# The first cross-attention's scores: stacks of one pair of heads, built through DRAM

## What was changed

A stack is now built for one pair of heads: 32 rows four times, the keys' high and low parts twice over, against the queries' high part (first two) and low part (last two). One matmul for each 512 columns then gives all four products, where two were needed. To lay the rows out, ScalarE and VectorE write the high and low part of a piece of keys (128 partitions x 512) to SBUF; SyncE stores it to DRAM, and four loads for each two pairs bring the rows back, 32 partitions each. ScalarE (even pairs) and GpSimd (odd pairs) copy them into the matmul's type. Queries make the same way through DRAM, once for the store and once a batch for the load. Four slots hold the rows of four pairs. The order of pieces in a batch changes (the keys' second chunk has its first half projected a batch ahead, and three pieces come before the first scores), the context gets two buffers and is loaded between two groups of row loads, the second low part of the context goes from GpSimd to VectorE, and the order of GpSimd's work is changed.

```diff
-Q_BANKS, FIRST_BANKS = (2, 3, 5, 6), (4, 7)
-KEYS_AT, VALUES_AT, NEXT_KEYS_AT = (0, 2), (1, 3, 5, 7), (4, 6)
+Q_BANKS, FIRST_BANKS = (2, 3), (4, 7, 5)
+KEYS_AT, VALUES_AT = 0, (1, 2, 5, 6)
+NEXT_KEYS_AT, NEXT_KEYS = (3, 4, 7), ((0, 0), (0, 1), (1, 0))
+KEY_SLOTS, KEY_PAIRS, COPIES, LAID_OUT, AT_ONCE = 4, D // PAIR_W, 4, 3, 3
...
-        k_stack = sb("phase", "k_stack", [P, STACKS, KEYS], F32R)
+        k_split = [sb("phase", f"k_split{k}", [P, 2, KEYS // 2], F32R) for k in range(2)]
+        k_rows = sb("phase", "k_rows", [P, KEY_SLOTS, KEYS])
+        k_pair = [sb("phase", f"k_pair{k}", [P, KEYS], F32R) for k in range(KEY_SLOTS)]
         V = sb("phase", "V", [P, KC, D])
+        q_split = nc.alloc_sbuf_tensor_at("q_split", [P, 2, DC, TOK], F32R, offset=place["phase"])
         probs = [sb("phase", f"probs{k}", [P, KEYS]) for k in range(2)]
         probsT = [sb("phase", f"probsT{k}", [P, KC, PAIRS, P]) for k in range(DC)]
-        q_part = [sb("phase", f"q_{n}", [P, STACKS, TOK], F32R) for n in ("hi", "lo")]
-        q_stack = [sb("phase", f"q_stack_{n}", [P, STACKS, 4, S], F32R) for n in ("hi", "lo")]
+        heads_of = sb("phase", "heads_of", [P, 2])
+        wq_c = sb("phase", "wq_c", [P, DC, D])
+        bq_c = sb("phase", "bq_c", [P, DC])
+        q_rows = sb("phase", "q_rows", [P, KEY_PAIRS, S])
+        q_pair = sb("phase", "q_pair", [P, KEY_PAIRS, 2, S], F32R)
...
+        q_parts = nc.dram_tensor("q_parts", (2, D, TOK), F32, kind="Internal").ap()
+        k_parts = nc.dram_tensor("k_parts", (DC, 2, P, KEYS), F32, kind="Internal").ap()
...
+        def copied(b, i):
+            return (odd_ready if i % 2 else even_ready), COPIES * b + (i // 2 + 1)
...
-            with sp.Fori(0, B - 1) as n:
-                sp.wait_ge(ctx_lo_ready, DC * n + DC)
-                sp.dma_start(ctx_raw[:], d["ctxT"][bass.ds(n + 1, 1)].rearrange("a p c n -> p (a c) n")).then_inc(ctx_loaded, 16)
+            def load_queries(b):
+                for z in range(4):
+                    sp.dma_start(q_rows[PAIR_W * z:PAIR_W * (z + 1)],
+                                 q_parts[z // 2, :, b * S:(b + 1) * S].rearrange("(r q) s -> q r s", q=PAIR_W)).then_inc(q_landed, 16)
+            def store_keys(piece, n, c, half):
+                sp.wait_ge(piece_taken, piece)
+                sp.dma_start(k_parts[c][:, :, half * 512:(half + 1) * 512].rearrange("h p n -> p h n"), k_split[(2 * c + half) % 2][:].bitcast(F32))\
+                    .then_inc(k_stored, 16)
+                sp.wait_ge(k_stored, 16 * n)
+            def load_keys(b, c, g):
+                i = PAIRS * c + 2 * g
+                if b or c:
+                    for of in range(2):
+                        sp.wait_ge(*copied(b if c else b - 1, (i + PAIRS) % 8 + of))
+                for z in range(4):
+                    sp.dma_start(k_rows[PAIR_W * z:PAIR_W * (z + 1), 2 * g:2 * g + 2, :],
+                                 k_parts[c, z % 2, 2 * PAIR_W * g:2 * PAIR_W * (g + 1), :].rearrange("(r q) n -> q r n", q=PAIR_W))\
+                        .then_inc(k_landed[g], 16)
+            def load_context(b):
+                sp.wait_ge(ctx_loaded, 16 * b)
+                if b > 1:
+                    sp.wait_ge(proj_done, piece_at(b - 2, VALUES_AT[-1]))
+                sp.dma_start(ctx_raw[b % 2][:], d["ctxT"][b]).then_inc(ctx_loaded, 16)
+            for c in range(DC):
+                sp.wait_ge(q_lo_ready, c + 1)
+                sp.dma_start(q_parts[:, c * P:(c + 1) * P, :].rearrange("h p n -> p h n"), q_split[:, :, c, :].bitcast(F32)).then_inc(q_stored, 16)
+            for half in range(2):
+                store_keys(half + 1, half + 1, 0, half)
+            sp.wait_ge(q_stored, 16 * DC)
+            load_queries(0)
+            load_keys(0, 0, 0)
+            load_keys(0, 0, 1)
+            load_context(1)
+            store_keys(3, 3, 1, 0)
+            for b in range(B):
+                store_keys(piece_at(b, KEYS_AT), 4 * b + 4, 1, 1)
+                load_keys(b, 1, 0)
+                if b < B - 1:
+                    sp.wait_ge(heads_ready, STACKS * b + STACKS)
+                    load_queries(b + 1)
+                load_keys(b, 1, 1)
+                if b < B - 1:
+                    for half in range(2):
+                        store_keys(piece_at(b, NEXT_KEYS_AT[half]), 4 * b + (5 + half), 0, half)
+                    load_keys(b + 1, 0, 0)
+                    if b < B - 2:
+                        load_context(b + 2)
+                    load_keys(b + 1, 0, 1)
+                    store_keys(piece_at(b, NEXT_KEYS_AT[2]), 4 * b + 7, 1, 0)
...
-            def split_heads(b):
-                for g in range(STACKS):
-                    pool.wait_ge(q_lo_ready, g + 1)
-                    if not (isinstance(b, int) and b == 0):
-                        pool.wait_ge(scores_done, 8 * b + (2 * g - 6))
-                    for q, to in zip(q_part, q_stack):
-                        last = nc.gpsimd.tensor_tensor(
-                            to[:, g], over(q[:, g, bass.ds(b * S, S)], 4, 1).bitcast(F32), over(part(table, TABLE, "quad"), S, 2),
-                            ALU.mult)
-                    last.then_inc(heads_ready, 1)
+            def split_heads(b, g):
+                if g == 0:
+                    pool.wait_ge(q_landed, 64 * b + 64)
+                if b:
+                    pool.wait_ge(scores_done, 8 * b + (2 * g - 6))
+                nc.gpsimd.tensor_tensor(
+                    q_pair[:, 2 * g:2 * g + 2], over(q_rows[:, 2 * g:2 * g + 2, :], 2, 2),
+                    over(over(heads_of[:], S, 2), 2, 1), ALU.mult).then_inc(heads_ready, 1)
+            def key_rows(b, i):
+                pool.wait_ge(k_landed[i % KEY_SLOTS // 2], 128 * b + (128 if i >= KEY_SLOTS else 64))
+                if b or i >= KEY_SLOTS:
+                    pool.wait_ge(scores_done, 8 * b + (i - 3))
+                nc.gpsimd.tensor_copy(k_pair[i % KEY_SLOTS][:], k_rows[:, i % KEY_SLOTS, :]).then_inc(odd_ready, 1)
...
-            context_low(0, 0, range(1))
-            split_heads(0)
+            context_low(0, 0)
+            for g in range(STACKS):
+                split_heads(0, g)
             taps_parts = filter_taps()
+            key_rows(0, 1)
+            key_rows(0, 3)
             next(taps_parts)
-            context_low(1, 1)
-            diagonals(0, 0)
-            split_heads(1)
-            next(taps_parts)
-            for b in range(1, B - 1):
-                diagonals(b - 1, 1)
-                next(taps_parts)
+            for b in range(B - 1):
+                if b:
+                    diagonals(b - 1, 1)
                 context_low(b + 1, (b + 1) % 2)
+                if b:
+                    key_rows(b, 3)
+                key_rows(b, 5)
+                if b:
+                    next(taps_parts)
                 diagonals(b, 0)
-                split_heads(b + 1)
+                key_rows(b, 7)
+                for g in range(STACKS - 1):
+                    split_heads(b + 1, g)
+                key_rows(b + 1, 1)
+                split_heads(b + 1, STACKS - 1)
+                if not b:
+                    next(taps_parts)
             diagonals(B - 2, 1)
+            for i in (3, 5, 7):
+                key_rows(B - 1, i)
...
-            def context_high(b, k):
-                act.wait_ge(ctx_loaded, 16 * b + 16)
-                for c in range(DC):
-                    nc.scalar.activation(ctx_hi[k][:, c, :], ctx_raw[:, c, :], ACT.Copy).then_inc(ctx_hi_ready, 1)
-            def key_piece(piece, c, half, bank=4):
+            def context_high(b, k, c):
+                if c == 0:
+                    act.wait_ge(ctx_loaded, 16 * b + 16)
+                nc.scalar.activation(ctx_hi[k][:, c, :], ctx_raw[k][:, c, :], ACT.Copy).then_inc(ctx_hi_ready, 1)
+            def key_rows(b, i):
+                act.wait_ge(k_landed[i % KEY_SLOTS // 2], 128 * b + (128 if i >= KEY_SLOTS else 64))
+                if i >= KEY_SLOTS or not (isinstance(b, int) and b == 0):
+                    act.wait_ge(scores_done, 8 * b + (i - 3))
+                nc.scalar.activation(k_pair[i % KEY_SLOTS][:], k_rows[:, i % KEY_SLOTS, :], ACT.Copy).then_inc(even_ready, 1)
+            def key_piece(piece, n, c, half, bank=4):
                 act.wait_ge(proj_done, piece)
-                for g in range(2):
-                    at = slice(64 * g, 64 * g + 64)
-                    nc.scalar.activation(k_stack[at, DC * c + g, half * 512:(half + 1) * 512], pb(bank)[at, :], ACT.Identity,
-                                         bias=part(first, FIRST, "bk")[at, c:c + 1]).then_inc(k_hi_ready, 1)
+                if not isinstance(n, int) or n > 2:
+                    act.wait_ge(k_stored, 16 * (n - 2))
+                nc.scalar.activation(k_split[(2 * c + half) % 2][:, 0, :], pb(bank), ACT.Identity,
+                                     bias=part(first, FIRST, "bk")[:, c:c + 1]).then_inc(k_hi_ready, 1)
             def batch(b, par, last):
```

(137 more changed lines are left out.)

37 lines of the change are left out of this document (26 added, 11 removed).

## The computation

```python
x = x + xattn(layernorm(x), ctx_1024, ctx_1024, w_q, w_k, w_v, w_o, b_q, b_k, b_v, b_o)

def xattn(query, key, value, ...):          # 16 heads of 16 columns
    q = split_heads(query @ w_q.T + b_q)    # 8 x 16 x 64 x 16
    k = split_heads(key @ w_k.T + b_k)      # 8 x 16 x 1024 x 16
    v = split_heads(value @ w_v.T + b_v)
    scores = einsum('bhqd,bhkd->bhqk', q, k) / 4
    return softmax(scores) @ v, heads joined, @ w_o.T + b_o
```

## Where the time went without the edit

| | us |
|---|---|
| median of 3 runs | 819.68 |
| lowest, highest | 814.38, 821.44 |
| the profiled execution | 821.22 |
| its span | 819.4 |
| PE busy (share) | 724.2 (88%) |
| DVE busy | 585.1 (71%) |
| ACT busy | 417.9 (51%) |
| POOL busy | 430.4 (53%) |
| mean granted TensorE clock | 0.96 |

### Profiler output for the unedited kernel

The page is one execution under the profiler, slowest core; times in us unless marked ns, Lnnn a source line. Parts: engine busy times, 40 slices in busy tenths (PEclk is TensorE's granted clock), DMA queues, the critical chain, the costliest instruction groups (busy, mean ns, idle before and its releaser), DMA issues.

```text
span 819.4 us, 14674 instructions
## 1 busy us (share of the span) xinstructions
PE 724.2 (88%) x5252; PEld 564.8 (69%) x5252; DVE 585.1 (71%) x1210; ACT 417.9 (51%) x777; POOL 430.4 (53%) x417
## 2 busy tenths in 40 slices
PE   7899999999999997599999999998997666776886
PEld 3677777877777776599999999984463222222576
DVE  4887877877877856217777777625463999999585
ACT  4656656557574532156666666532337644432331
POOL 5646424455353523647777778465121879864120
PEclk9999999999999996799999999999999789989999
DMA  8101011010102069589988988987533800001000
GB/s 341 64 5 53 2 52 51 0 51 0 52 0 104 1 259 400 210 319 325 420 326 337 339 327 339 368 324 290 206 111 105 333 0 0 1 0 38 1 0 27
DMA packets 21225, 126.60 MB, mean 155 GB/s; under 512 B 2304, under 2 KB 6800, under 8 KB 13872
## 3 DMA queue, kind: packets, MB, share of 16 engines
q1 hardware_dynamic: 18288, 118.00, 37.8%
q0 software_dynamic: 2880, 7.87, 2.5%
HBM read 115.04 MB, written 10.81 MB: 154 GB/s over the span
## 4 chain that ended last, share of the span: by engine, by line
PE 56%; DVE 17%; POOL 10%; issue 8%; ACT 5%; DMA 2%; another core or an unknown queue 0%; DVEq 0%; SPq 0%; ACTq 0%; POOLq 0%; PEldq 0%
PE banks L1854 51%; DVE banks L1760 6%; PE banks L1921 4%; DVE k_stack L1324 3%; POOL inject L924 3%; POOL y_rows L878 2%; ACT k_stack L982 1%; DVE negmax_raw L1376 1%; ACT ctx_hi L974 1%; DMA first<-in_first 1%; POOL f_lo L944 1%; DMA y_slots<-y_tile 1%; POOL rstd L622 1%; DVE shown L1770 1%; PE banks L2089 1%
## 5 line engine op out<-in xcount | busy, mean ns | idle before, releaser
L1854 PE MATMUL banks<-xT,raw 128*128 128x128 f32 x992 | 152.5, 277 | 0.7 <-DVE xT L1582 0.6
L1854 PEld LDWEIGHTS banks<-xT,raw 128*128 128x128 f32 x992 | 136.0, 193 | 4.0 <-issue 1.7
L858 POOL TENSOR_TENSOR w_lo<-raw,w_hi 128x1024 fp32r<-128x1024 f32 x48 | 113.2, 2378 | 2.0 <-ACT w_hi L1067 1.0
L1854 PE MATMUL banks<-shown,table 128*128 128x512 f32 x128 | 72.3, 695 | 42.2 <-DVE shown L1770 35.5
L995 ACT ACTIVATE probs<-banks,negmax 128x1024 f32<-128x1024 f32 x64 | 71.4, 1116 | 58.6 <-DVE negmax L1379 57.9
L924 POOL TENSOR_TENSOR inject<-BCbc,drive 128x1024 f32<-128x1024 f32 x32 | 75.0, 2351 | 36.3 <-DVE banks L1760 21.0
L1098 ACT ACTIVATE banks<-banks,later 128x128 f32<-128x128 f32 x192 | 65.1, 339 | 53.5 <-PE banks L1854 52.3
L1376 DVE TENSOR_REDUCE negmax_raw<-banks 128x1 f32<-128x1024 f32 x64 | 77.9, 1218 | 19.3 <-PE banks L1854 19.2
L1854 PEld LDWEIGHTS banks<-shown,table 128*128 128x128 f32 x128 | 24.6, 212 | 86.5 <-DVE shown L1770 67.7
L1588 DVE CAST mid_hi<-banks 128x128 fp32r<-128x128 f32 x192 | 55.3, 288 | 33.2 <-ACT banks L1098 30.9
L1760 DVE TENSOR_TENSOR_SCAN banks<-banks,inject 128x1024 f32<-128x1024 f32 x32 | 73.2, 2288 | 3.3 <-POOL inject L924 3.3
(11 more groups left out here) (315 smaller groups left out, 1758.0 us busy)
## 6 DMA issues: line engine op xcount, KB each, us to landing
raw<-in_w SPq DMA_DIRECT2D x31, 2048.0 KB, 8.8
ctx_raw<-in_ctxT SPq DMA_DIRECT2D x8, 1024.0 KB, 4.8
ctxT<-in_ctxT SPq DMA_DIRECT2D x4, 2048.0 KB, 10.5
ctxN<-in_ctxN SPq DMA_DIRECT2D x4, 2048.0 KB, 12.7
BCbc<-bc_rows SPq DMA_DIRECT2D x6, 1024.0 KB, 14.0
x_slots<-zero SPq DMA_DIRECT2D x1, 3968.0 KB, 12.0
y_slots<-y_tile POOLq DMA_DIRECT2D x28, 128.0 KB, 6.9
wf<-in_w SPq DMA_DIRECT2D x9, 384.0 KB, 6.0
```

The source lines that it names most:

```text
L858: nc.gpsimd.tensor_tensor(w2_lo[i % WB][:, cols], raw[i % WB][:, EW // 2:][:, cols], w2_hi[i % 2][:, cols].bitcast(F32), ALU.subtract).the ...
L1854: return nc.tensor.matmul(o, lhsT, rhs, start=start, stop=stop)
```

## Forecast, written ahead of the run

The prediction took TensorE to bound the first attention before and after the change. Its terms summed as 819.7 - 29 (score matmuls) + 8 (stalls) + 4 (start) = 803 us; it predicted 804 us, range 790 to 824.

## On the chip

Change in run time: +5.4%.

The kernel became slower: 861.04 us median (857.74 to 867.30) against 816.63 us in the runs beside it, a ratio of 1.0539 with a 95% interval of 1.0508 to 1.0571. The profiled execution has a span of 861.8 us.

The account below looks back on a forecast made before the run.

Parts of the forecast that it names:

- The saving, 29 us for half of the score matmuls: First attention, TensorE: two matmuls of 512 columns a pair instead of four save 0.45 us a pair, 29 us over 64 pairs.
- the shorter key pieces: First attention, VectorE: key pieces fall from eight to four a batch; four took 3.06 us, paying for the 2.53 us context part.
- The stalls, 8 us, one a batch: First attention: SyncE's serial stores and loads, close to 30 us a batch, cause stalls of about 1 us a batch, 8 in all.
- the 341 GB/s of the program's first slice: DMA in the first attention: the rate assumed for five 1 MB loads a batch, 3 us each.
- The rival, a serial DMA chain of 36 us a batch and 838 us: First attention: the DMA chain needs 36 us a batch, not 30; every batch waits, about 838 us; slower by over 1%: 0.18.
- The start, 4 us net: Before the first scores: some 8 us later, half made good by pieces projected ahead and the shorter query projection, 4 us net.
- VectorE's 25 us: First attention: VectorE, busy 25.07 of 32 us before, was to stay near 25 of the new 30.2 us a batch.

## Afterwards

### Why the prediction was wrong

The forecast was 804 us, faster, in a range from 790 to 824 us; measured were 861 us. The main cause of the loss is that the keys' way through DRAM, not TensorE, sets the pace of the first attention after the change; the second cause is that GpSimd's new order holds up the last batch. As it is, the changed kernel took 861.0 us (1.0539 of the kernel before), and with GpSimd's order mended 847.2 us (1.0344). With the DRAM way shortened as well (row loads over 128 partitions, not waiting for a store, and reading the context in place of the keys, so that only the time counts) it took 807.6 us (0.9844): the way through DRAM as it was built cost some 40 us, the order some 14. The kernel before with the same two savings, half of the score matmuls and shorter key pieces, and no way through DRAM (for its time alone, too) took 790.9 us (0.9603).

Against the forecast (2.6 us less in each batch, 4 us more at the start) the miss is shared by three parts of about the same size: some 22 us in batches 2 to 7, 20 us in the start with batch 1, and 20 us in batch 8.

- *The saving, 29 us for half of the score matmuls.* Its size was right for two savings together and not for the one named. The kernel before with half of the products and no other edit gave a ratio of 0.9941, 5 us, because TensorE then waited for the bank of the key projections. Together with key pieces taken in one instruction an engine instead of two they gave 0.9603, some 32 us, and a batch of 29.6 us against 34.0. The prediction had counted the shorter key pieces as relief for VectorE alone; in truth they are on TensorE's path, through the bank. That the change brings both savings at once was luck for this term.
- *The stalls, 8 us, one a batch.* This is the step that failed. The prediction priced a store and a load at 3.7 + 4.8 = 8.5 us from loads of the kernel before, set them against 15 us from a piece to its use, and put no price on what lies around them. Store and load lie on a loop from one pair's scores over projection, store, row load and copy to the scores that use them. In one turn of it, read from the trace, the store took 2.7 us and the row load 6.7 us, 9.4 in all; around them lay 7.2 us: scores and projection (3.1), ScalarE's and VectorE's parts (1.5), a wait of SyncE for the store before (1.3) and the copy (1.3). This turn is 16.5 us; the other turn of the same batch is 18.4 us, as SyncE waits 3.2 us there for the store before. Batches 2 to 7 took 35.1 us instead of 30.4 (the 34.0 before, less 3.6 for the matmuls): 4.7 us of stalls in each, 28 us in these six.
- *Why the load is longer.* It writes 32 partitions at a time. With the DMA queues full, a stretch of such loads moved 216 GB/s; with the same bytes over 128 partitions it was 286 GB/s. The prediction had taken the 341 GB/s of the program's first slice. The Trainium skill states a rule for this, in "SBUF — State Buffer", section "Door 1: The DMA port swizzle": what counts is how many of SBUF's 16 ports the partitions reach, and 32 neighbouring partitions reach only 8, about 218 GB/s at best. By that rule the trace agrees, at 216 GB/s. Without the wait for stores the batch fell to 33.0 us, with wide loads to 32.4 us, with both (and GpSimd's order mended) to 30.6 us: the loop has both parts, latency and the queues' rate.
- *The rival, a serial DMA chain of 36 us a batch and 838 us.* It was close on the batch (35.1 us), but not by its mechanism alone: of the 34.9 us of the two turns, stores, row loads and waits for an earlier store make up some 23, and the rest is work of the engines between them. The kernel's time was 23 us above it, for the start and the last batch.
- *The start, 4 us net.* The first scores came 12.4 us later, not 8, and the pieces projected ahead show no gain: TensorE stood still for 5.2 us behind a key piece whose buffer waited for a store. Batch 1 took 38.7 us against 30.2, with TensorE's granted clock at 0.67 to 0.73 from 20 to 60 us. That is 21 us in all. The rows are a part of it: with wide row loads batch 1 took 31.5 us, without the wait for stores 35.0 us.
- *The last batch, not in the sum.* It cost 17.4 us. GpSimd works through its list in order; the copies of the last rows were put ahead of the remaining filter work, and the diagonals of inverted sums that TensorE needs stay behind both. TensorE waited 16.5 us for them. With the filter work moved into GpSimd's waits for rows, and nothing else changed, the batch fell from 43.7 to 29.8 us and the kernel to 847.2 us; with the DRAM way shortened as well the batch took 23.7 us. The prediction had read GpSimd's busy time, 14.6 of 32 us, as room, and did not follow its order to the end.
- *A reading and a sum.* VectorE's 25 us were read from a stretch of 32 us and set against a batch; for a batch of 33.8 us they are 26.5 us. Nothing hung on it: after the change VectorE was busy 24.2 us a batch. The terms add up to 803 us, one less than the forecast.

What stays open is how much of the start could be won back: no run changed the start's order of transfers, and VectorE's first row maximum, 24.7 us into the kernel before, stayed at 35.2 to 38.0 us in every run that kept the way through DRAM.

### What to carry to other kernels

A round trip through DRAM inside a software pipeline is priced as a loop: from the first use, through projection, store, landing, load and copy, back to the next use, with the work of every engine on the way, and counted as often as the batch needs it; a stage that an engine filled to 96% becomes a waiting one if that loop is longer than the stage. Price the load in its own shape (how many partitions it writes), not by the next best load of the same bytes. And when work that waits for a transfer is put into an in-order engine, follow what stands behind it to the last batch: an engine that is half idle can still hold up everything.

### What the runs showed of the hardware

- Stretches of row loads (1 MB in four, beside the small query loads) moved 216 GB/s when each load wrote 32 partitions and 286 GB/s when each wrote 128, at a DMA share of 1.00 and 1.02. The sources differed (stored keys, context), but narrow loads from the context also moved only 231 GB/s at a share of 0.90, where wide ones moved 239 GB/s at 0.72.
- SyncE needs time to issue: four loads of a group took 1.73 us of its queue, some 0.43 us each, and the queries' four 1.8 to 1.9 us.
- VectorE's subtraction for the context's low part took 2.53 us at the start, beside a GpSimd subtraction of the same size, and 1.22 us on average in the batches of the kernel after; the prediction had used the longer figure.
